# Halo products on four parts of TensorE's array, last samples stored in the last stage

## The chip, the cores and the metric

The kernel runs on all 8 cores of one Trainium2 chip. Every core works on its own share of the images and channels, and the time is that of the slowest core in device microseconds. The kernel before takes 2737.48 us (median of 3 runs, 2735.57 to 2942.56).

## The reference, cut to what matters

The program is a chain of four image layers over a batch of 32 images with 16 channels of 64 x 64 pixels: a patch and window attention (L0), a layer that computes offsets by a 3x3 convolution, samples nine places of every pixel bilinearly and weighs them (L1), and two residual blocks of two 3x3 convolutions each (L2, L3). The change touches the end of L1 and all of L2 and L3:

```python
# L1, end: nine samples of each pixel, weighed and summed over the places, plus bias
#   y[b, h, w, c] = sum_k samples[..., c, k] * W_ws[c, k] + b_ws[c],  then added to the layer's input
def _conv2d_same(x, w, b):
    y = jax.lax.conv_general_dilated(x, w, window_strides=(1, 1), padding=((1, 1), (1, 1)),
                                     dimension_numbers=('NCHW', 'OIHW', 'NCHW'))
    return y + b[None, :, None, None]
# L2 and L3, each:  x = x + conv2(relu(conv1(x)))
```

## The kernel before, in words

Six stages follow each other, and each ends with a barrier of all engines: three of L0 (to about 1400 us), `offset_planes` (the offsets' convolution, stored to DRAM as planes and signs), `sample_and_weigh` (the longest, tensors `smp_...`) and `finish_images` (tensors `fin_...`).

`offset_planes` also loads what the later stages hold in the tensors `ready_...`. Its SP queue issues the loads of its input in 8 groups; behind the third group (`READY_AT`, L1290) stand the loads of the constants, among them the convolutions' weights `ready_conv_band` and `ready_conv_halo`. ACT stores each group's planes and signs (L1353, L1356), and before it writes a buffer of that group again it waits for the store of three groups earlier.

`sample_and_weigh` walks over 32 pairs (two images of one channel). For each pair TensorE, ACT, GpSimd (POOL) and VectorE (DVE) sample all places; DVE copies the result (L1912), separates it into two tiles (L1919, L1923), and in the next pair's turn SP stores them: `centre_v` (L1676), eight pieces of `value_off` and eight of `value_sym` (L1684), then four small ones (L1688). The stored samples are read again in 32 units of 4 x 128 x 144 numbers. A unit is loaded by SP (`taken`, and `x_in` with the lines of the input), multiplied with the weights on POOL, reduced on DVE, turned by TensorE, and added to the input on DVE into `ready_mixed_image`, the input of L2. Pairs 17 to 31 carry one unit each (units 0 to 14). After pair 31 SP stores the last pair and waits for it before the stage ends (`store(PAIRS - 1)`, `samples_written(PAIRS)`).

`finish_images` does the other 17 units and the 16 convolutions (4 images of this core x 4 layers, in the order of `CONVS`: images 0 and 1 through all four layers, then images 2 and 3). An image stands in 128 lanes: 8 row phases x 16 channels, the phases by `phase_lane`, so that all even phases stand in lanes 0 to 63 and all odd ones in 64 to 127. One convolution is, on TensorE: three products with the `band` weights, 128 lanes to 128 lanes (one for each column shift `dx`, L2149), and six with `halo` weights, 128 lanes to 32 (L2152 into lanes 0 to 31, L2154 into 96 to 127), which carry what comes from the neighbouring group of rows. A float32 product of this kind shows as two records in the trace. After each convolution TensorE turns up to two units (L2136). ACT does bias and relu of even layers (L2167), DVE bias and addition of odd ones (L2198), besides the reduction (L2191) and the final addition of the units (L2181), and SP stores each finished image.

Of the kernel before, what the change touches and what calls it, by code (L numbers as in the profile page):

```python
# [14 lines left out]
PAD = SIDE + 2  # L15
# [1437 lines left out]
def weighed_early():  # L1453

    per_channel = BATCH // PAIR
    return OWN_CH * per_channel - (per_channel + 1)


class Ready:


    def __init__(self, nc, ctx):
# [17 lines left out]
        self.conv_band = sb("conv_band", [FULL, 4, TAPS, FULL])  # L1480
        self.conv_halo = sb("conv_halo", [FULL, 4, 2, TAPS, QUARTER])
# [35 lines left out]
    def loads(self, ins):  # L1517
# [8 lines left out]
            (self.ident[:], ins["identity"]), (self.b_col[:], ins["b_ws"]), (self.conv_band[:], ins["conv_band"]),  # L1526
            (self.conv_halo[:], ins["conv_halo"]), (self.conv_bias[:], ins["conv_bias"])]
# [6 lines left out]
def sample_and_weigh(nc, own, residual, planes, signs, samples, ready):  # L1534
# [3 lines left out]
    with ExitStack() as ctx:  # L1538
# [40 lines left out]
        DELAY = IN_C + 1  # L1579
        assert UNITS * OWN == PAIRS  # L1580
# [9 lines left out]
        centre_v = sb("centre_v", [SIDE, PAIR, SIDE])  # L1590
        value = sb("value", [FULL, COLS])
        value_off = sb("value_off", [FULL, COLS])
        value_sym = sb("value_sym", [FULL, COLS])
# [16 lines left out]
        off_stored, rest_stored = sem("off_stored"), sem("rest_stored")  # L1610
        REST = 16 * (1 + FIELD)
        SPLITS = 3
        SIDES = 2 * GROUP
        OFF = 16 * 2 * SIDES
# [45 lines left out]
        def unit_of(q):  # L1660

            return q - DELAY if q >= DELAY else None

# [4 lines left out]
        def _(sp):  # L1668
# [4 lines left out]
            def store(q):  # L1673
# [4 lines left out]
                for t, first in ((value_off, 0), (value_sym, FIELD + 1)):  # L1678
                    for r in range(GROUP):
                        fields = samples[c, first:first + FIELD, b.start + r // 2, :].rearrange(  # L1680
                            "m (k h s e x) -> s e m k h x", h=2, s=2, e=2, x=HALF)
                        for s in range(2):
                            lane = r * QUARTER + 8 * s
                            sp.dma_start(fields[s, r % 2], t[lane:lane + 8, :].rearrange("p (h x) -> p h x", h=2)  # L1684
                                         ).then_inc(off_stored, 16)
# [5 lines left out]
            flat = samples.rearrange("c k b x -> (c k b x)").rearrange("(u t p k) -> u p t k", t=UNIT, p=FULL, k=TERMS)  # L1691

# [4 lines left out]
            def load_unit(u, s):  # L1697
                sp.dma_start(taken[s][:], flat[bass.ds(u, 1)].rearrange("u p t k -> (u p) t k")).then_inc(taken_loaded[s], 16)
                sp.dma_start(x_in[s][:].rearrange("p r w -> p (r w)"),
                             residual[u // UNITS * CH:(u // UNITS + 1) * CH, u % UNITS * UNIT_ROWS:(u % UNITS + 1) * UNIT_ROWS, :]  # L1700
                             .rearrange("c (t r) w -> t c (r w)", r=TWO)).then_inc(x_loaded[s], 16)

            def body(q, slot, before, after, unit):
# [4 lines left out]
                if unit is not None:  # L1708
                    sp.wait_ge(residual_laid, PHASES * 16)

                    since(sp, y_done, unit - 1)
                    samples_written(q - 1)
                    load_unit(unit, 1 - slot)
# [18 lines left out]
            store(PAIRS - 1)  # L1732
            samples_written(PAIRS)
# [137 lines left out]
        def _(dve):  # L1871
# [67 lines left out]
            def sum_terms(u, t):  # L1939
                if t % 2 == 0:  # L1940
                    dve.wait_ge(terms_done, 2 * u + t // 2 + 1)
                if t == 0:

                    if u:
                        dve.wait_ge(line_done, lines_by((u + DELAY - 1) * STEPS + CENTRE_AT))
# [3 lines left out]
            def finish_unit(u, s, turned):  # L1949
                dve.wait_ge(x_loaded[s], (uses(u, s) + 1) * 16)  # L1950
                for r in range(TWO):
                    last = dve.scalar_tensor_tensor(
                        mixed_image[r * UNIT_P:(r + 1) * UNIT_P, u // UNITS, 1 + u % UNITS, 1:1 + SIDE],
                        turned[:, r, :], b_col[:, 0:1], x_in[s][:, r, 1:1 + SIDE], ALU.add, ALU.add)
                last.then_inc(y_done, 1)
# [7 lines left out]
        def _(pool):  # L1963
# [20 lines left out]
            def body(q, slot, before, after, unit):  # L1984
                for p in range(STEPS):
                    if p in TERM_AT and unit is not None:
                        make_terms(unit, 1 - slot, TERM_AT.index(p))
# [46 lines left out]
def phase_lane(r):  # L2034

    return r % 2 * (ROW_PHASES // 2 * CH) + r // 2 * CH


def finish_images(nc, residual, samples, ready, out, y_stored):
# [3 lines left out]
    with ExitStack() as ctx:  # L2043
# [12 lines left out]
        UNIT_ROWS = UNIT * TWO  # L2056
        UNITS = SIDE // UNIT_ROWS
        FIRST, LAST = weighed_early(), OWN * UNITS
        SLOTS, SUM_RING = 6, 4
        band, halo, bias, x = ready.conv_band, ready.conv_halo, ready.conv_bias, ready.mixed_image  # L2060
        inner, block_out = (sb(n, [FULL, OWN, GROUP_ROWS + 2, PAD]) for n in ("inner", "block_out"))
        y = sb("y", [FULL, OWN, COLS])
        taken = [sb(f"taken{s}", [FULL, UNIT, TERMS]) for s in range(SLOTS)]
        x_in = [sb(f"x_in{s}", [UNIT_P, TWO, PAD]) for s in range(SLOTS)]
# [5 lines left out]
        taken_loaded, x_loaded = ([sem(f"{n}{s}") for s in range(SLOTS)] for n in ("taken_loaded", "x_loaded"))  # L2070
# [8 lines left out]
        UNITS_AFTER = [[FIRST]] + [[u for u in (FIRST + 2 * c - 1, FIRST + 2 * c) if u < LAST] for c in range(1, len(CONVS))]  # L2079

        EVEN, ODD = ([c for c in CONVS if c[0] % 2 == odd] for odd in range(2))

# [9 lines left out]
        def loads_of(u, s):  # L2092
            return len(range(FIRST + (s - FIRST) % SLOTS, u + 1, SLOTS))

# [7 lines left out]
        def _(sp):  # L2102
            flat = samples.rearrange("c k b x -> (c k b x)").rearrange("(u t p k) -> u p t k", t=UNIT, p=FULL, k=TERMS)
            for u in range(FIRST, LAST):
                s, i = u % SLOTS, u // UNITS

                since(sp, unit_done, u - SLOTS - FIRST + 1)
                sp.dma_start(taken[s][:], flat[u]).then_inc(taken_loaded[s], 16)
                sp.dma_start(x_in[s][:].rearrange("p r w -> p (r w)"),
                             residual[i * CH:(i + 1) * CH, u % UNITS * UNIT_ROWS:(u % UNITS + 1) * UNIT_ROWS, :]  # L2110
                             .rearrange("c (t r) w -> t c (r w)", r=TWO)).then_inc(x_loaded[s], 16)
# [6 lines left out]
        def _(pool):  # L2118
            for u in range(FIRST, LAST):
                n, s = u - FIRST, u % SLOTS  # L2120
                pool.wait_ge(taken_loaded[s], loads_of(u, s) * 16)

                since(pool, sums_done, n - 1)
                pool.tensor_tensor(terms[n % 2][:].rearrange("p (t c) k -> p t (c k)", t=UNIT), taken[s][:],
# [4 lines left out]
        def _(pe):  # L2129
            pe.wait_ge(pads_zero, 4)  # L2130
            def turn(u):
                n = u - FIRST
# [6 lines left out]
            for k, (layer, i) in enumerate(CONVS):  # L2139
                if layer:  # L2140
                    wait_finished(pe, layer - 1, i)
                else:

                    since(pe, unit_done, (i + 1) * UNITS - FIRST)
                if k >= RING:
                    wait_finished(pe, *CONVS[k - RING])
                a, t = acc[k % RING], source[layer]
                for dx in range(TAPS):
                    pe.matmul(a[:], band[:, layer, dx, :], t[:, i, 1:1 + GROUP_ROWS, dx:dx + SIDE],  # L2149
                              start=dx == 0, stop=False, skip_group_check=True)  # L2150
                for dx in range(TAPS):
                    pe.matmul(a[0:QUARTER, :], halo[:, layer, 0, dx, :], t[:, i, 0:GROUP_ROWS, dx:dx + SIDE],  # L2152
                              start=False, stop=dx == TAPS - 1, skip_group_check=True)
                    last = pe.matmul(a[FULL - QUARTER:FULL, :], halo[:, layer, 1, dx, :],  # L2154
                                     t[:, i, 2:2 + GROUP_ROWS, dx:dx + SIDE],
                                     start=False, stop=dx == TAPS - 1, skip_group_check=True)
                last.then_inc(conv_done, 1)
                for u in UNITS_AFTER[k]:
                    turn(u)
# [11 lines left out]
        def _(dve):  # L2171
# [4 lines left out]
            def finish_unit(u):  # L2176
                n, s, i = u - FIRST, u % SLOTS, u // UNITS
                dve.wait_ge(turned_done, n + 1)
                dve.wait_ge(x_loaded[s], loads_of(u, s) * 16)
                for r in range(TWO):  # L2180
                    last = dve.scalar_tensor_tensor(x[r * UNIT_P:(r + 1) * UNIT_P, i, 1 + u % UNITS, 1:1 + SIDE],  # L2181
                                                    turned[n % SUM_RING][:, r, :], ready.b_col[:, 0:1], x_in[s][:, r, 1:1 + SIDE],
# [3 lines left out]
            def sum_unit(u):  # L2186
                n = u - FIRST
# [13 lines left out]
            for u in UNITS_AFTER[0]:  # L2201
                sum_unit(u)
                finish_unit(u)
            for u in UNITS_AFTER[1]:
                sum_unit(u)
            for k, (layer, i) in enumerate(CONVS):
                if k:
                    for u in UNITS_AFTER[k + 1] if k + 1 < len(CONVS) else []:
                        sum_unit(u)
                if layer % 2:  # L2210
                    add_inputs(k)
                if k:
                    for u in UNITS_AFTER[k]:
                        finish_unit(u)
# [150 lines left out]
```

## Time and profile before

| | |
|---|---|
| median of 3 runs | 2737.48 us |
| the profiled execution, its own time | 2744.64 us |
| its span (slowest core, 7) | 2742.9 us |
| spans of the 8 cores | 2692.5 to 2742.9 us |
| TensorE busy on core 7 | 2493.4 us (91%) |
| VectorE, ScalarE, GpSimd busy | 60%, 53%, 33% |
| mean DMA rate | 109 GB/s |

Each row of the views below gives a start in microseconds from the start of the span, or a stretch, and what was done there. SPq, ACTq and POOLq are the engines' queues that issue transfers. An idle time in brackets stands before the work of its row, with what ended it.

### The profile page before, as it was taken

The page shows a single profiled execution, that of the slowest core. Times are in us where ns is not written, and L with a number is a line of the kernel's source. Part 1 is how long each engine was busy: PE and PEld are TensorE (multiplying, and loading weights), DVE is VectorE, ACT ScalarE, POOL GpSimd, SP SyncE. Part 2 cuts the span into 40 slices and gives each one's busy share as a digit, 9 for nine tenths or more (in the row PEclk, how much of TensorE's full clock was granted, in tenths as well). Part 3 has the DMA queues.
Part 4 walks back from the last instruction along what each step waited for, and adds up shares of the span by engine and source line. Part 5 has one row for each costly group of instructions (what it writes and reads, how often), then busy time and mean ns, then how long its engine had stood idle before and what let it go on. Part 6 is the DMA issues. An engine that isn't in the chain of part 4 may idle for free. (4 is left out here: it accounts for less than half of the span.)

```text
span 2742.9 us, 53125 instructions; the slowest of 8 cores (2692.5 to 2742.9 us)
## 1 busy us (share of the span) xinstructions
PE 2493.4 (91%) x20484; PEld 1323.2 (48%) x20484; DVE 1637.6 (60%) x2588; ACT 1450.0 (53%) x1782; POOL 905.6 (33%) x1248
## 2 busy tenths in 40 slices
PE   1888889999999969889968499999999999999969
PEld 0333348888888848677832133333333333333322
DVE  7143316666655656555645466666666777777742
ACT  2243432222212223333313599999999999999920
POOL 1111111100001100000033466666666666666631
PEclk9999999999999989999989699999999999999989
DMA  7898870222211468999569221111111111111121
GB/s 214 261 302 275 296 217 13 54 46 43 44 39 39 135 151 236 220 256 258 166 145 300 91 38 26 26 26 27 26 25 31 36 35 35 35 36 36 32 64 42
DMA packets 234994, 300.20 MB, mean 109 GB/s; under 512 B 113732, under 2 KB 183512, under 8 KB 215768
## 3 DMA queue, kind: packets, MB, share of 16 engines
q1 hardware_dynamic: 202968, 251.54, 32.6%
q10 hardware_dynamic: 25600, 23.55, 3.2%
q0 software_dynamic: 6176, 21.72, 3.0%
q8 instruction: 164, 2.69, 0.4%
q14 instruction: 86, 0.70, 0.1%
HBM read 249.05 MB, written 46.68 MB: 108 GB/s over the span
## 5 line engine op out<-in xcount | busy, mean ns | idle before, releaser
L1862 ACT ACTIVATE smp_away<-smp_t 128x1024 int32<-128x1024 f32 (+1 forms) x1056 | 1008.2, 1012 | 64.1 <-PE smp_t L1771 44.8
L1873 DVE SCALAR_TENSOR_TENSOR smp_picked<-smp_away,smp_line 128x512 f32<-128x512 int32 x1024 | 657.7, 683 | 320.6 <-PE smp_line L1805 314.3
L1972 POOL TENSOR_SCALAR smp_near<-smp_away 128x512 f32<-128x512 int32 (+1 forms) x1056 | 672.2, 639 | 392.3 <-ACT smp_away L1862 372.0
L1805 PE MATMUL smp_line<-smp_near,ready_image 64*64 64x512 f32 (+1 forms) x4352 | 546.6, 576 | 1.6 <-DVE smp_picked L1873 0.5
L1767 PE MATMUL smp_t<-ready_coords,ready_spread 64*64 64x512 bf16 x2048 | 406.3, 390 | 39.8 <-PEq L37 38.1
L1771 PE MATMUL smp_t<-ready_coords,ready_spread 64*64 64x512 bf16 x2048 | 402.2, 390 | 0.0
L1826 PE MATMUL smp_value_ps<-smp_picked,ready_fold 128*32 128x256 f32 x4096 | 327.2, 391 | 0.8 <-DVE smp_picked L1873 0.8
L671 PE MATMUL att_proj<-feats_coarse,att_w_coarse 128*128 128x512 f32 x768 | 306.0, 398 | 8.3 <-DMA att_bias_rows<-in_conv_w_b_dram 8.3
L673 PE MATMUL att_proj<-feats_fine,att_w_coarse 128*128 128x512 f32 x768 | 300.2, 391 | 0.0
L672 PE MATMUL att_proj<-feats_coarse,att_w_fine 128*128 128x512 f32 x768 | 299.7, 390 | 0.0
L1767 PEld LDWEIGHTS smp_t<-ready_coords,ready_spread 64*64 64x64 bf16 x2048 | 112.9, 105 | 378.4 <-issue 185.3
L316 PE MATMUL fr_v_ps<-fr_slots,fr_wx 128*128 128x512 f32 x512 | 235.4, 613 | 37.4 <-ACT fr_wx L361 23.2
L1120 ACT ACTIVATE late_rows_coarse<-late_rows 128x2048 fp32r<-128x2048 f32 x60 | 113.6, 1913 | 225.3 <-PE exp_acc L1068 121.3
L896 POOL TENSOR_TENSOR att_w_fine<-w_ring,att_w_coarse 128x1024 fp32r<-128x1024 f32 x24 | 58.5, 2440 | 492.8 <-ACT att_w_coarse L755 492.8
L860 DVE SCALAR_TENSOR_TENSOR att_conv<-att_v_pad,att_tap,att_conv 128x480 f32<-128x480 f32 (+1 forms) x256 | 214.9, 839 | 9.0
L1826 PEld LDWEIGHTS smp_value_ps<-smp_picked,ready_fold 128*32 128x32 f32 x4096 | 80.6, 108 | 288.7 <-issue 249.7
L1153 DVE TENSOR_TENSOR late_rows_fine<-late_rows,late_rows_coarse 128x2048 fp32r<-128x2048 f32 x60 | 136.3, 2291 | 122.3 <-ACT late_rows_coarse L1120 122.3
L316 PEld LDWEIGHTS fr_v_ps<-fr_slots,fr_wx 128*128 128x128 f32 x512 | 96.7, 195 | 166.1 <-issue 116.0
L671 PEld LDWEIGHTS att_proj<-feats_coarse,att_w_coarse 128*128 128x128 f32 x768 | 144.9, 189 | 37.1 <-DMA att_bias_rows<-in_conv_w_b_dram 9.1
L673 PEld LDWEIGHTS att_proj<-feats_fine,att_w_coarse 128*128 128x128 f32 x768 | 144.6, 188 | 31.3
L672 PEld LDWEIGHTS att_proj<-feats_coarse,att_w_fine 128*128 128x128 f32 x768 | 145.0, 189 | 28.4
L1805 PEld LDWEIGHTS smp_line<-smp_near,ready_image 64*64 64x64 f32 x4352 | 144.0, 131 | 29.0 <-DVE smp_picked L1873 20.8
(214 smaller groups left out, 2793.4 us busy)
## 6 DMA issues: line engine op xcount, KB each, us to landing
fr_slots<-in_Wv_w_dram SPq DMA_DIRECT2D x64, 1024.0 KB, 7.6
late_rows<-in_Wout_w_dram SPq DMA_DIRECT2D x64, 1024.0 KB, 8.7
planes<-off_out ACTq DMA_DIRECT2D x8, 1536.0 KB
ready_coords<-planes SPq DMA_DIRECT2D x256, 48.0 KB
attended<-exp_lines ACTq DMA_DIRECT2D x32, 264.0 KB, 14.6
off_x_in<-attended SPq DMA_DIRECT2D x16, 528.0 KB
w_ring<-in_pool_pixels_dram SPq DMA_DIRECT2D x16, 512.0 KB, 5.2
fr_x<-in_tokens_dram POOLq DMA_DIRECT2D x16, 512.0 KB, 9.3
```

Source lines behind the costliest of these rows:

```text
L316: last = pe.matmul(v_ps[j][:], wx[g % WX_RING][:, c, :], slots[k % RING][:, at:at + COLS], start=g == 0 and c == 0, stop=g == GROUPS - 1 a ...
L671: pe.matmul(proj[a][:], w_coarse[a][:, c, :], feats_coarse[:, j, c, :], start=c == 0, stop=False)
L672: pe.matmul(proj[a][:], w_fine[a][:, c, :], feats_coarse[:, j, c, :], start=False, stop=False)
L673: last = pe.matmul(proj[a][:], w_coarse[a][:, c, :], feats_fine[:, j, c, :], start=False, stop=c == KC - 1)
L860: link(dve.scalar_tensor_tensor(acc, src, tap[:, t:t + 1], acc, ALU.mult, ALU.add))
L1767: pe.matmul(t[half * SIDE:(half + 1) * SIDE, 0, :], spread[0:XROW, 0, half * SIDE:(half + 1) * SIDE], pixels[0:XROW, at * n:(at + 1) * n], ...
L1771: last = pe.matmul(t[half * SIDE:(half + 1) * SIDE, 1, :], spread[XROW:FULL, 0, i * SIDE:(i + 1) * SIDE], pixels[XROW:FULL, k * n:(k + 1) ...
L1805: last = pe.matmul(line[half * SIDE:(half + 1) * SIDE, 0:n], image[slot][i * SIDE:(i + 1) * SIDE, :], rhs, start=True, stop=True)
L1826: last = pe.matmul(value_ps[r * QUARTER:(r + 1) * QUARTER, at], fold[:, row, :], picked[(2 * g + i) % (2 * GROUP)][:, e * HALF:(e + 1) * H ...
L1862: act.activation(away[step % AWAY_RING][:, :, 0:n], t_ps[s][:, :, 0:n], ACT.Abs, scale=ONE).then_inc(away_done, 1)
L1873: dve.scalar_tensor_tensor(to, by, ONE, line, ALU.subtract, ALU.mult).then_inc(picked_done, 1)
L1972: pool.tensor_scalar(near[w % X_RING][:, 0:n], away[step % AWAY_RING][:, 0, 0:n], -1.0 / ONE, 1.0, ALU.mult, ALU.add).then_inc(weight_done, 1)
```

## The change

- Weights: `conv_band` and `conv_halo` (768 and 384 KB) become one tensor `conv_taps` (1920 KB), in two versions, one for even and one for odd images. It is loaded by SP at the end of the loop of `sample_and_weigh`, no longer in `offset_planes`; `finish_images` waits for it (`taps_loaded`).
- Layout: in odd images the lane halves are swapped (`phase_lane(r, swapped)`; the host swaps them back).
- Halo products: each reads only the 64 lanes that hold its neighbouring row, so it uses 64 x 32 of the array. Convolutions go in couples, one of an even and one of an odd image; for each `dx` the two halo products of the one and the two of the other are issued one after another. They use four distinct groups of 32 columns, two of them with rows 0 to 63 and two with rows 64 to 127.
- Units: they are weighed in the order in which their samples are complete (`unit_order`), from pair 10 on. So 22 are in the loop, 10 in the last stage. Unit 22 (complete after pair 30) is loaded before the stage ends, the nine others after the last pair is stored.
- The stores of the last pair move into `finish_images`: `centre_v`, `value_off` and the small ones on SP, the eight of `value_sym` on POOL. The last stage's zeroing of the padding is waited for from the second layer on only.

```diff
-        DELAY = IN_C + 1
+        ORDER, FIRST_AT = unit_order(), first_unit_at()
...
             pairs(sp, body)
-            store(PAIRS - 1)
-            samples_written(PAIRS)
+            sp.dma_start(ready.conv_taps[:], conv_taps).then_inc(taps_loaded, 16)
+            for n, u in enumerate(weighed_late()):
+                sp.dma_start(last_of.x_in[:, n].rearrange("p r w -> p (r w)"), unit_lines(residual, u)).then_inc(last_of.x_loaded, 16)
+            samples_written(PAIRS - 1)
+            for n, u in enumerate(weighed_late()):
+                if last_pair_of(u) < PAIRS - 1:
+                    sp.dma_start(last_of.taken[:, n], unit_samples(samples, u)).then_inc(last_of.taken_loaded[n], 16)
...
+            def band(k, layer, i, steps):
+                for dx in steps:
+                    last = pe.matmul(acc[k % RING][:], taps[:, layer, i % 2, dx, 0:FULL], source[layer][:, i, 1:1 + GROUP_ROWS, dx:dx + SIDE],
+                                     start=dx == 0, stop=k % 2 == 1 and dx == TAPS - 1, skip_group_check=True)
+                return last
+
+            def edges(k, layer, i, dx):
+                for first in range(2):
+                    row = 0 if first else ROW_PHASES - 1
+                    near = phase_lane(ROW_PHASES - 1 - row, i % 2) // SIDE * SIDE
+                    to = phase_lane(row, i % 2) // QUARTER * QUARTER
+                    shift = 2 if row else 0
+                    last = pe.matmul(acc[k % RING][to:to + QUARTER, :], taps[near:near + SIDE, layer, i % 2, dx, FULL:],
+                                     source[layer][near:near + SIDE, i, shift:shift + GROUP_ROWS, dx:dx + SIDE],
+                                     start=False, stop=k % 2 == 0 and dx == TAPS - 1, skip_group_check=True)
+                return last
+
+            pe.wait_ge(taps_loaded, 16)
+            for k in range(0, len(CONVS), 2):
+                (layer, i), (_, j) = CONVS[k:k + 2]
+                begin(k, layer, i)
+                band(k, layer, i, range(TAPS))
+                for n in BETWEEN.get(k, []):
+                    turn(n)
+                begin(k + 1, layer, j)
+                band(k + 1, layer, j, range(1))
                 for dx in range(TAPS):
...
+                    last = edges(k, layer, i, dx)
+                    edges(k + 1, layer, j, dx)
                 last.then_inc(conv_done, 1)
-                for u in UNITS_AFTER[k]:
-                    turn(u)
+                for n in UNITS_AFTER[k]:
+                    turn(n)
+                band(k + 1, layer, j, range(1, TAPS)).then_inc(conv_done, 1)
+                for n in UNITS_AFTER[k + 1]:
+                    turn(n)
```

TensorE at the start of the last stage, before (`fin_acc0` is the accumulator of image 0, `fin_acc1` of image 1; 32x512 are halo products):

```order
L2149 MATMUL fin_acc0<-ready_mixed_image,ready_conv_band 128x512 x3
L2152 MATMUL fin_acc0<-ready_mixed_image,ready_conv_halo 32x512
L2154 MATMUL fin_acc0<-ready_mixed_image,ready_conv_halo 32x512
...
L2136 MATMUL fin_turned0<-ready_ident,fin_sums0 64x128
L2149 MATMUL fin_acc1<-ready_mixed_image,ready_conv_band 128x512 x3
```

And in the changed kernel:

```order
L2213 MATMUL fin_acc0<-ready_mixed_image,ready_conv_taps 128x512 x3
L2213 MATMUL fin_acc1<-ready_mixed_image,ready_conv_taps 128x512
L2223 MATMUL fin_acc0<-ready_mixed_image,ready_conv_taps 32x512 x2
L2223 MATMUL fin_acc1<-ready_mixed_image,ready_conv_taps 32x512 x2
...
L2213 MATMUL fin_acc1<-ready_mixed_image,ready_conv_taps 128x512 x2
L2198 MATMUL fin_turned0<-ready_ident,fin_sums0 64x128
L2213 MATMUL fin_acc2<-fin_inner,ready_conv_taps 128x512 x3
```

The halo products of both images stand together, behind the first band product of the second image, and the unit turned after the first convolution is now turned after the second.

SP's queue around the end of the loop, before:

```order
L1671 DMA ready_side<-signs 8x8x64 x8
L1676 DMA samples<-smp_centre_v 64x2x64
L1684 DMA samples<-smp_value_off 4x4x256 x8
L1684 DMA samples<-smp_value_sym 4x4x256 x8
L1688 DMA samples<-smp_value 2x64 x4
L1538 UNCONDITIONAL_BRANCH
L2101 UNCONDITIONAL_BRANCH
L2108 DMA fin_taken<-samples 128x4x144
```

And in the changed kernel (`L1596` ends the loop's stage, `L2157` begins the last one):

```order
L1724 DMA ready_side<-signs 8x8x64 x8
L1777 DMA ready_conv_taps<-in_conv_taps_dram 128x3840
L1779 DMA last_x_in<-residual 64x1x132 x10
L1783 DMA last_taken<-samples 128x4x144
L1596 UNCONDITIONAL_BRANCH
L2157 UNCONDITIONAL_BRANCH
L2160 DMA samples<-last_centre_v 64x2x64
L2163 DMA samples<-last_value_off 4x4x256 x8
L2167 DMA samples<-last_value 2x64 x4
L2172 DMA last_taken<-samples 128x4x144 x9
```

The last pair's stores stand behind the stage's end, and eight of them have left SP for POOL's queue, ahead of its products:

```order
L2183 DMA samples<-last_value_sym 4x4x256 x8
L2188 TENSOR_TENSOR fin_terms<-last_taken,ready_w_all 128x576 x10
```

## Rows read from the trace of the kernel before

**Rows 1.** Chain of waits at the end: start, duration, engine, tensor, line.

```profile
2711.70 2.77 PE fin_acc L2149 x6
2714.48 0.55 PE fin_acc L2152
2715.03 0.42 PE fin_acc L2152
...
2717.18 2.77 PE fin_acc L2149 x6
...
2739.12 0.75 DVE fin_y L2198
```

**Rows 2.** Timeline between the loop and the last stage: start, duration, engine, line.

```profile
2614.90 5.68 SPq L1671 DMA_DIRECT2D ready_side<-signs  x8
2625.43 0.64 PE L1826 MATMUL smp_value_ps<-smp_picked,ready_fold 128*32 128x256 f32 x8 [0.84 <-DVE smp_picked L1873]
2627.59 0.69 DVE L1923 SCALAR_TENSOR_TENSOR smp_value_off<-smp_value,smp_value_sym 128x512 f32<-128x512 f32 x1
2628.98 5.11 SPq L1684 DMA_DIRECT2D samples<-smp_value_off  x8
2640.55 1.35 SPq L1688 DMA_DIRECT2D samples<-smp_value  x4
2643.78 0.40 SPq L2108 DMA_DIRECT2D fin_taken<-samples  x1
2645.25 5.49 PE L2149 MATMUL fin_acc<-ready_mixed_image,ready_conv_band 128*128 128x512 f32 x6 [19.18 <-DVE fin_block_out L2174]
```

**Rows 3.** Stretches of TensorE: stretch, length, busy, granted clock, DMA share, GB/s.

```profile
2628.00:2630.00 2.00, 0.00 (x0) 1.00 0.07 16
2630.00:2632.00 2.00, 0.00 (x0) 0.55 0.10 25
```

**Rows 4.** One instruction of each pair on VectorE: pairs 15, 16, then 26, 27.

```profile
2081.15 0.28 DVE L1885 COPY smp_centre_v<-smp_line 64x128 f32<-64x128 f32 x1
2114.54 0.28 DVE L1885 COPY smp_centre_v<-smp_line 64x128 f32<-64x128 f32 x1
...
2452.47 0.28 DVE L1885 COPY smp_centre_v<-smp_line 64x128 f32<-64x128 f32 x1
2486.20 0.28 DVE L1885 COPY smp_centre_v<-smp_line 64x128 f32<-64x128 f32 x1
```

**Rows 5.** Timeline of `offset_planes`: the second half of TensorE's work.

```profile
1452.55 53.41 PE L1320 MATMUL off_raw<-off_x_in,off_band 128*32 128x512 f32 x480 [7.13 <-DMA off_x_in<-attended]
```

**Rows 6.** Stretches of all engines: busy, then clock, DMA share and GB/s.

```profile
1080.00:1300.00 220.00, 200.41 (x863) 164.37 (x861) 125.38 (x97) 73.91 (x44) 4.84 (x9) 0.95 0.92 242
1440.00:1500.00 60.00, 52.87 (x480) 14.51 (x476) 29.68 (x32) 17.76 (x28) 24.00 (x9) 0.94 1.02 305
```

**Rows 7.** Issues of transfers: KB each, median us to landing.

```profile
late_rows<-in_Wout_w_dram SPq DMA_DIRECT2D x58, 1024.0 KB, 8.7
```

**Rows 8.** Timeline of TensorE in the loop: products on four parts.

```profile
1600.24 0.64 PE L1826 MATMUL smp_value_ps<-smp_picked,ready_fold 128*32 128x256 f32 x8
1601.05 1.03 PE L1805 MATMUL smp_line<-smp_near,ready_image 64*64 64x512 f32 x8
```

**Rows 9.** VectorE in the last stage: an addition, two finished units, two sums.

```profile
2665.54 0.75 DVE L2198 SCALAR_TENSOR_TENSOR fin_block_out<-fin_acc,ready_conv_bias,ready_mixed_image 128x512 f32<-128x512 f32 x1 [2.78 <-PE fin_acc L2154]
2666.21 1.16 DVE L2181 SCALAR_TENSOR_TENSOR ready_mixed_image<-fin_turned,ready_b_col,fin_x_in 64x64 f32<-64x64 f32 x4
2667.40 1.41 DVE L2191 TENSOR_REDUCE fin_sums<-fin_terms 128x64 f32<-128x576 f32 x2
```

**Rows 10.** Tiles `w_ring` and `fin_taken`: count, min/median/max ns, then landing.

```profile
L245 POOL DMA_DIRECT2D w_ring<-fr_qk x16: 489/489/519, 100.9 to 108.2; - x16
...
L2124 POOL TENSOR_TENSOR fin_terms<-fin_taken,ready_w_all x17: 1420/1427/1438, 2648.9 to 2688.0; 128x576 f32<-128x576 f32 x17
...
DMA to landing us min/median/max: 3.7/3.8/4.6
```

More of the change, by code:

```diff
@@ L1578, in sample_and_weigh @@
         UNITS = SIDE // UNIT_ROWS
-        DELAY = IN_C + 1
-        assert UNITS * OWN == PAIRS
+        ORDER, FIRST_AT = unit_order(), first_unit_at()
+        assert all(last_pair_of(ORDER[n]) <= FIRST_AT + n - 2 for n in range(PAIRS - FIRST_AT))
         UNIT_P = UNIT * CH
@@ L1660, in unit_of @@
         def unit_of(q):
-            return q - DELAY if q >= DELAY else None
+            return q - FIRST_AT if q >= FIRST_AT else None
         def uses(u, s):
@@ L1712, in body @@
                     samples_written(q - 1)
-                    load_unit(unit, 1 - slot)
+                    load_unit(unit, unit % 2)
                 if after:
@@ L1986, in body @@
                     if p in TERM_AT and unit is not None:
-                        make_terms(unit, 1 - slot, TERM_AT.index(p))
+                        make_terms(unit, unit % 2, TERM_AT.index(p))
                     near_step(q, p)
@@ L2055, in finish_images @@
         UNIT_P = UNIT * CH
[L2056 to L2060, printed above, removed]
+        UNITS = SIDE // (UNIT * TWO)
+        LATE = weighed_late()
+        LAST_PAIR = OWN_CH * BATCH // PAIR - 1
+        SUM_RING = 4
+        taps, bias, x = ready.conv_taps, ready.conv_bias, ready.mixed_image
         inner, block_out = (sb(n, [FULL, OWN, GROUP_ROWS + 2, PAD]) for n in ("inner", "block_out"))
         y = sb("y", [FULL, OWN, COLS])
-        taken = [sb(f"taken{s}", [FULL, UNIT, TERMS]) for s in range(SLOTS)]
-        x_in = [sb(f"x_in{s}", [UNIT_P, TWO, PAD]) for s in range(SLOTS)]
+        sym_stored = sem("sym_stored")
+        taken, x_in, taken_loaded, x_loaded = last_of.taken, last_of.x_in, last_of.taken_loaded, last_of.x_loaded
+        off_stored, rest_stored = last_of.off_stored, last_of.rest_stored
         terms = [sb(f"terms{s}", [FULL, UNIT * CH, PLACES]) for s in range(2)]
@@ L2137, in turn, with begin @@
                              ).then_inc(turned_done, 1)
-            for k, (layer, i) in enumerate(CONVS):
+            def begin(k, layer, i):
                 if layer:
                     wait_finished(pe, layer - 1, i)
+                    pe.wait_ge(pads_zero, 4)
                 else:
-                    since(pe, unit_done, (i + 1) * UNITS - FIRST)
+                    since(pe, unit_done, units_of(i))
                 if k >= RING:
                     wait_finished(pe, *CONVS[k - RING])
-                a, t = acc[k % RING], source[layer]
-                for dx in range(TAPS):
[L2149 to L2156, printed above, removed]
-                last.then_inc(conv_done, 1)
-                for u in UNITS_AFTER[k]:
-                    turn(u)
```

192 lines of the change are left out of this document (110 added, 82 removed).

## The prediction, made blind

> **What bounds the kernel now.** I read four views in order. The chain of waits [rows 1] shows the end: TensorE alone, convolution after convolution. One starts at 2711.70 and the next at 2717.18, so it takes 5.47 us: six band records in 2.77, then a first pair of halo records in 0.55 and five more in 0.42 to 0.43 each. Counted in slots of about 0.43 us (one float32 record of 512 columns; two halo records share a slot) that is 12 slots, 5.13 us, and 0.34 for the two changes between band and halo. DVE's last sum stands 0.03 us behind the last product, and from there to the end are 3.83 us (2739.09 to the span's 2742.9).
>
> The timeline at the boundary [rows 2] shows that TensorE ends the loop at 2626.07 and begins the last stage at 2645.25. In between DVE works to 2628.28, SP issues 21 stores to 2641.90, and the stage's end waits for them. The granted clock falls meanwhile [rows 3]: full (2.4 GHz) at 2628 to 2630, 0.55 on average in the next 2 us, that is mostly at the lower level of 1.2 GHz. So the first six band records take 5.49 us, not 2.84, and the last stage starts 2.65 us poorer. From 2645.25 to the last product at 2739.09 are 93.84 us.
>
> The loop before that is periodic [rows 4]: 33.39 us between two pairs without a unit, 33.73 to 33.75 with one. And in `offset_planes` TensorE waits 7.13 us for its input [rows 5] while the DMA engines are full, share 1.02 at 305 GB/s [rows 6].
>
> **The change part by part**, on core 7, the slowest.
>
> 1. *Start of the last stage.* With the stores gone from the stage's end, its last work is DVE's at 2628.28 or SP's. SP finishes `ready_side` at 2620.58 [rows 2], then issues the weights (about 0.5 us), ten `x_in` at about 0.55 (33 KB each, as one of the stores takes 0.64) and one unit: to about 2627.3, so DVE is last. The barrier costs what lies between SP's last store, landed about 2642.8, and 2643.78: 1 us. Then TensorE could start at 2629.3, without the zeroing that delayed it by 1.4 us before. But it waits for the weights, 1920 KB = 1.97 MB, issued at 2620.7. At 242 GB/s, the rate of the stretch that loads 1024 KB pieces [rows 6], they take 8.1 us, with about 1.5 to begin and land: 2630.5. Bounds: 2629.3 (transfer hidden) and 2638.1 (two landings of 8.7 us [rows 7] one after the other). I take 2630.5, since nothing else of weight is under way. Start: **-14.75 us**.
>
> 2. *Clock.* TensorE is idle 4.4 us in place of 19. Before, the clock fell about 4 us after its last work [rows 3], so I expect a short slow stretch still: 2.2 us, between 0 and the 2.65 of before.
>
> 3. *Halo products.* A couple of convolutions has 12 band slots and, if all four halo products of one `dx` run at once, 6 halo slots in place of 12: 18 x 0.427 + 0.34 = 8.03 us, before 10.94. The trace has no 64 x 32 product. The nearest rows [rows 8] are eight records 64*64 in 1.03 us and eight 128*32 (256 columns) in 0.64: four parts at once, two slots and a fill. Bounds for the couple: 8.03, and 10.6 with only two at once (24 slots, 0.34). I take 8.03, as these rows have 64 rows and 32 columns, though not together. Eight couples: 64.2 us.
>
>  What the rows show has one gap: products in different row halves write to different tensors there (`smp_line`, one for each image). Here the two halo products of one image lie in different row halves and accumulate in one bank, on different lanes. The Trainium skill (TensorEngine Tiling (Array Packing), Gotcha 1: PSUM Pressure) says that different row tiles cannot access the same PSUM bank simultaneously. No row here shows it. By that rule the gain of this part is nothing; by the column groups being distinct it is whole. I hold the second likelier, and the first is a rival below.
>
> 4. *Units on TensorE and DVE in the last stage.* Ten turns cost 0.8 us (two of them lengthen a convolution in the chain by 0.15). TensorE now also waits for DVE at three places around the couple of layer 3 (images 0 and 1). After its halo products DVE does an addition 0.75, four half units 1.16 and two sums 1.41 [rows 9] = 3.3 us, while TensorE has two turns and four band slots, 2.05: 1.3 us lost. Then DVE adds, finishes two, sums two, finishes two, 4.5 us in all, against a band of 2.6 and two turns: another 1.3. With 0.5 at the couple before: **3.1 us**. DVE's order puts these in a row; bounds 0 and 6.
>
>  The stores of the last pair run beside this. SP: centre 0.64, eight `off` 5.11, to 2635.0; POOL: eight at 0.49 [rows 10], from 2629.3 to 2633.2. Both have landed by 2637 or so, small ones 1.35, landed by 2640.5, then nine loads landing after 3.8 [rows 10]: 2644.3 to about 2649. POOL multiplies at 1.43 each, so the second unit (the first of the nine) has its sum by 2646.5. TensorE asks for it behind the third couple's halo products, at 2630.5 + 2 x 8.03 + 6.3 + 2.2 = 2655. There are 8 us to spare. What waits behind SP's wait for the stores is the nine loads and the images' stores; behind POOL's eight transfers its first product, whose sum TensorE wants at 2640.7 and gets at 2635.5. Also hidden.
>
>  The last stage from first to last product: 64.2 + 2.2 + 0.8 + 3.1 = 70.3, against 93.84: **-23.5 us**.
>
> 5. *Seven more units in the loop*: 7 x 0.35 [rows 4] = **+2.45 us**. Both bounds lie close, as fifteen periods show the same.
>
> 6. *Weights gone from `offset_planes`*: 1152 KB = 1.18 MB less where the DMA engines are full: at 305 GB/s 3.9 us, and two issues of SP (0.5 each) ahead of TensorE's input. TensorE's wait [rows 5] can shrink, and the later stores, on which ACT waits, move up as well. Bounds: 0 (another transfer takes the place) and 7.1 (the whole wait). I take **-4 us**, the bytes' own time.
>
> 7. The tail of 3.83 us stays. The new layout itself adds no instruction: band products, bias, additions keep their number and shapes.
>
> Sum: -14.75 - 23.5 + 2.45 - 4.0 = **-39.8 us**. The profiled execution took 2744.64 us with a span of 2742.9, so it would give 2704.8; it lies 7.2 above the median of 2737.48, which would become **2698 us**, 1.5% faster.
>
> **Rivals.**
>
> - *Only two halo products at once.* Two halo products of one image lie in different row halves and in one bank, and the second waits for the first. 8 x 6 x 0.427 = 20.5 us come back: 2698 + 20.5 = 2718. For it: no row has two row halves in one bank. Against it: four column groups run at once [rows 8], and here each has its own. This is the rival that the Trainium skill's page TensorEngine Tiling (Array Packing) speaks for.
> - *The weights come late.* 1.97 MB on one queue, ahead of `x_in` and the stores; at two landings of 8.7 us [rows 7] the stage starts at 2638.1, 7.6 later, and the gain in `offset_planes` may be less than 4: about 2708. For it: one wait is removed and another put in its place at the same spot. Against it: the DMA engines are nearly idle there, share 0.10 [rows 3].
> - *On the other side: the four halo products run one after another.* TensorE would not keep 64 x 32 parts apart, and each product takes its own slots: 12 x 2 x 0.427 = 10.25 us in a couple instead of 2.56, 7.7 more, eight times 61.5: 2698 + 61.5 = 2759, slower by 0.8%. It decides from a halo part of 2.56 + 39.8 / 8 = 7.5 us in a couple. Against it: before, two 128*32 halo products already share a slot, and 64*64 products run four at once [rows 8].
> - *More than thought*: full clock, no waits for DVE, all 7.1 us in `offset_planes`: 2.2 + 3.1 + 3.1 better, 2690.
>
> **How the numbers follow.** Forecast (four at once, weights by about 2631): 0.70, within 2690 to 2708. Two at once 0.15, late weights 0.10, one after another 0.03, something larger in my favour 0.02. The predicted time is 2698. The range takes in the best case with a few microseconds of run to run difference, and the case of two at once: 2685 to 2720. About 2% (55 us) is what a measurement of this kernel can tell from no change: faster by more needs a time below 2682.7, slower by more one above 2792.2. Nearly all cases lie between: faster 0.05, same 0.93, slower 0.02.
>
> **What would show it.** In the changed profile: halo records of one `dx` starting within a few hundredths of a microsecond of each other, eight records to some 0.85 us, and couples of 8.0 to 8.3 us (two at once: 10.6). First band product near 2626.5 + 4.4 on the shifted axis, that is some 4 to 5 us after the loop's last product. Periods of 33.74 us from pair 10 on. TensorE's second wait in `offset_planes` near 3 us. Waits for DVE of 1 to 1.5 us behind the couple of layer 3. The prediction is wrong if TensorE waits for the weights beyond 6 us, if turning units waits for POOL or for a load, or if a couple takes over 9 us.

## The result and the profile after

The changed kernel takes 2705.26 us (median of 5 runs) against 2738.89 before (median of 5). In some executions of either kernel the cores of one die are granted a lower clock and take some per cent longer, so the ratio leaves these executions out, and where one die was like that in a profiled execution only the cores of the other one (0 to 3) are compared. The ratio is 0.9861, with a 95% interval of 0.9835 to 0.9888: 38 us faster (31 to 45), where 39.8 were forecast. The time lies inside the forecast range, and the gain is clear of zero but under the 2% that the prediction took as its limit, as it expected. The profiled execution has a span of 2694.3 us on the slowest core.

The trace tells more than the total, since the stages can be compared core by core. The table has the mean of the 8 cores in one execution of each kernel, from the starts of the first and last TensorE records of each stage (the last column ends with the span). The gap therefore contains the last record of the loop, 0.3 us: TensorE's idle time on core 7 is 4.12 us in place of 19.18.

| us | to the offsets' first product | offsets' stage, to the loop's first product | loop | gap to the last stage | last stage to the end |
|---|---|---|---|---|---|
| before | 1384.8 | 134.1 | 1081.3 | 19.4 | 97.3 |
| changed | 1375.2 | 132.7 | 1083.5 | 4.4 | 75.0 |
| difference | -9.6 | -1.4 | +2.2 | -15.0 | -22.3 |
| forecast | 0 | -4.0 | +2.45 | -14.75 | -23.5 |

The last four differences make -36.5 us. The first is in code that the change did not touch, and it is the run's own: in two further executions of the changed kernel that point lay at 1381.2 and 1384.8 (cores 0 to 3), and in four kernels of the experiments below, which have the same code up to there, at 1378.2 to 1408.8. So the two spans (2742.9 and 2694.3) flatter the change by about ten microseconds.

Chain of waits in the changed kernel, one halo block and the band products around it (start, duration, what):

```profile
2631.83 1.29 PE fin_acc L2213 x3
2633.12 2.71 PE fin_acc L2223 x24
2635.82 4.49 PE fin_acc L2213 x10
```

24 halo records now take 2.71 us; before, one convolution alone had 6 slots of halo products, 2.7 us [rows 1]. The timeline of TensorE shows a whole couple, and what follows where units are turned:

```profile
2629.52 3.60 PE L2213 MATMUL fin_acc<-fin_inner,ready_conv_taps 128*128 128x512 f32 x8
2633.05 2.78 PE L2223 MATMUL fin_acc<-fin_inner,ready_conv_taps 64*32 64x512 f32 x24
2635.76 1.99 PE L2213 MATMUL fin_acc<-fin_inner,ready_conv_taps 128*128 128x512 f32 x4
2637.58 3.60 PE L2213 MATMUL fin_acc<-fin_block_out,ready_conv_taps 128*128 128x512 f32 x8
...
2655.16 0.30 PE L2198 MATMUL fin_turned<-ready_ident,fin_sums 128*64 128x128 f32 x1 [0.40 <-DVE fin_sums L2277]
2655.82 0.30 PE L2198 MATMUL fin_turned<-ready_ident,fin_sums 128*64 128x128 f32 x1 [0.36 <-DVE fin_sums L2277]
...
2660.20 1.13 PE L2213 MATMUL fin_acc<-ready_mixed_image,ready_conv_taps 128*128 128x512 f32 x2 [0.90 <-DVE ready_mixed_image L2268]
```

From 2629.52 to 2637.58 is one couple, 8.06 us, where two convolutions took 10.94 before. How many halo records are under way at once is seen by short stretches of this one line (stretch, length, TensorE busy and records in it, weight loads, clock, DMA share, GB/s):

```profile
2633.15:2633.45 0.30, 0.30 (x4) 0.05 (x7) 1.00 1.11 346
2634.15:2634.30 0.15, 0.15 (x4) 0.00 (x0) 1.00 1.12 357
2635.50:2635.80 0.30, 0.30 (x4) 0.00 (x0) 1.00 1.13 340
```

Four at the beginning, in the middle and at the end. All eight halo blocks on all eight cores show the same six slots of four. The boundary of the loop and the last stage, which answers to [rows 2]:

```profile
2613.59 0.64 PE L1876 MATMUL smp_value_ps<-smp_picked,ready_fold 128*32 128x256 f32 x8 [0.84 <-DVE smp_picked L1923]
2615.75 0.69 DVE L1973 SCALAR_TENSOR_TENSOR last_value_off<-last_value,last_value_sym 128x512 f32<-128x512 f32 x1
2609.11 7.47 SPq L1779 DMA_DIRECT2D last_x_in<-residual  x10
2616.62 0.48 SPq L1783 DMA_DIRECT2D last_taken<-samples  x1
2618.31 0.64 SPq L2160 DMA_DIRECT2D samples<-last_centre_v  x1
2618.36 6.59 PE L2213 MATMUL fin_acc<-ready_mixed_image,ready_conv_taps 128*128 128x512 f32 x8 [4.12 <-PEq L37]
```

DVE is done at 2616.44, SP issues its last transfer until 2617.10, and 1.2 us later the last stage begins. The weights' load was issued at 2608.49 and landed after 7.8 us, so they were there (issues of transfers: KB, us to landing):

```profile
ready_conv_taps<-in_conv_taps_dram SPq DMA_DIRECT2D x1, 1920.0 KB, 7.8
```

The clock fell all the same (stretches of TensorE, columns as in [rows 3]):

```profile
2616.00:2618.00 2.00, 0.00 (x0) 0.85 0.32 95
2618.00:2620.00 2.00, 1.64 (x2) 0.50 0.73 202
2622.00:2624.00 2.00, 2.00 (x4) 0.50 0.24 53
```

### The profile page after: what moved, and what is told of

It is laid out like the page before. It is cut to its first block and busy times, and to the rows that moved or that the text cites. A ratio compares the mean times of both kernels' runs of the same rounds, so it can differ in the third digit from the quotient of the medians.

```text
span 2694.3 us, 53160 instructions; the slowest of 8 cores (2649.1 to 2694.3 us)
## 1 busy us (share of the span) xinstructions
PE 2493.8 (93%) x20484; PEld 1329.7 (49%) x20484; DVE 1639.8 (61%) x2609; ACT 1453.8 (54%) x1782; POOL 910.2 (34%) x1263
## 5 line engine op out<-in xcount | busy, mean ns | idle before, releaser
L316 PE MATMUL fr_v_ps<-fr_slots,fr_wx 128*128 128x512 f32 x512 | 258.6, 666 | 14.9 <-DMA fr_slots<-in_Wv_w_dram 9.4
L316 PEld LDWEIGHTS fr_v_ps<-fr_slots,fr_wx 128*128 128x128 f32 x512 | 105.9, 212 | 155.7 <-issue 133.5
```

What stands on the lines that cost most here:

```text
L316: last = pe.matmul(v_ps[j][:], wx[g % WX_RING][:, c, :], slots[k % RING][:, at:at + COLS], start=g == 0 and c == 0, stop=g == GROUPS - 1 a ...
```

## Experiments

The stages of the other kernels are told in the columns of the table above (means over the 8 cores unless said otherwise).

### Halo products image by image

```diff
                 for dx in range(TAPS):
                     last = edges(k, layer, i, dx)
-                    edges(k + 1, layer, j, dx)
                 last.then_inc(conv_done, 1)
+                for dx in range(TAPS):
+                    edges(k + 1, layer, j, dx)
```

> The changed kernel, only the order of the halo products in a couple differs: the six of the first image, then the six of the second, not alternating by dx. My theory: column groups decide what runs at once. The two halo products of one image (distinct columns, distinct row halves, one bank) still share a slot, as before the change, so a couple has 12 halo slots in place of 6: 8.06 + 2.56 = 10.6 us each, the last stage 71.8 + 20.5 = 92 us from first to last product, and the time about 20 us above the changed kernel (2705), that is about 2725. Rival, that two row halves can't write one bank at the same time: each halo product of an image then waits for the other, 24 slots, couples of 15.7 us, and about 2766.

Neither size came. The last stage took 81.9 us in place of 75.0, 6.9 more and not 20.5 or 61; the ratio to the kernel before is 0.9888 (0.9824 to 0.9952), which can't be told from the changed kernel's. The 24 halo records of a couple take 3.59 us on the chain, two slots more than 2.71:

```profile
2650.30 3.59 PE fin_acc L2223 x24
2653.89 5.35 PE fin_acc L2213 x12
```

The stretches of that line show where the two slots are (columns as above):

```profile
2650.30:2650.60 0.30, 0.30 (x2) 0.07 (x4) 1.00 1.12 353
2651.30:2651.45 0.15, 0.15 (x4) 0.00 (x0) 1.00 1.10 327
2652.20:2652.35 0.15, 0.15 (x4) 0.00 (x0) 1.00 1.14 330
2653.65:2653.85 0.20, 0.20 (x2) 0.00 (x0) 1.00 0.36 110
```

Two records at once in the first two slots, four in the middle four, two in the last two: 4 + 16 + 4 = 24. One image has only two parts of the array, so four at once from the third slot on means that products of the second image run beside the first image's second and third `dx`, although they stand behind them in the program. TensorE reached past products whose part was busy to ones whose part was free. The records don't name their part, but a second sign agrees: the record that reports the first image's halo products done starts 2.18 us after the block's first, which is in the sixth slot. By the end of that slot 20 records have started; twelve are the first image's, so eight are the second's. All 64 blocks of this run (eight on each core) have these counts.

The wait between row halves that the rival supposes did not happen. In the first two slots the two records at once are those of one image, in two row halves and one bank. Four at once, in a couple with two banks, also leave no arrangement without two row halves in one bank.

### Lane halves not swapped

```diff
-def phase_lane(r, swapped):
-    return (r + swapped) % 2 * (ROW_PHASES // 2 * CH) + r // 2 * CH
+def phase_lane(r, swapped):
+    return r % 2 * (ROW_PHASES // 2 * CH) + r // 2 * CH
```

(and the targets of the units' additions and the host's reordering accordingly)

> The changed kernel with the lane halves not swapped in odd images: the four halo products of a dx then lie on only two parts of the array (rows 64 to 127 with columns 0 to 31, rows 0 to 63 with columns 96 to 127), two on each. Issue order, couples and the 64-row products stay. My term of 20.5 us for four at once against two: halo products of a couple take 12 slots (5.1 us) and not 6, a couple 10.6 and not 8.06 us, the stretch from the last stage's start to the end about 75.0 + 20.5 = 95.5 us. Rival, after the experiment that issued them image by image lost only 7 us: TensorE reaches ahead to products of free parts, so little depends on order or place, and it is +7 us or less. Two parts for 24 records leave no way below 12 slots, so I hold the first: 95.5, and whole kernel about 20 us slower than the changed one.

The last stage took 95.1 us on cores 0 to 3, and 75.3 for the changed kernel run beside it: +19.8, the forecast term. The halo block of a couple is 5.34 us, 12 slots (timeline of TensorE, core 0):

```profile
2690.32 5.34 PE L2223 MATMUL fin_acc<-fin_inner,ready_conv_taps 64*32 64x512 f32 x24
2695.59 1.99 PE L2213 MATMUL fin_acc<-fin_inner,ready_conv_taps 128*128 128x512 f32 x4
```

So the four parts are worth 20 us, and the swap is what gives them; giving up the order of issue alone cost 7. Whether the swap would do without the cut to 64 lanes was not tried: in [rows 8] products of 128 rows on four column groups run at once as well.

### Last pair's stores before the stage's end

```diff
             pairs(sp, body)
...
-            samples_written(PAIRS - 1)
+            store(PAIRS - 1)
+            samples_written(PAIRS)
```

(and none in the last stage)

> The changed kernel, but the last pair's stores are all on SP before the loop's stage ends, as before the change. Theory: TensorE's idle time between the loop and the last stage goes back from 4.4 to about 18 us (21 issues of about 13 us and their landing; a little less than the 19.4 of before, since the zeroing isn't waited for), and the clock's slow stretch stays at 3 us. So +13 to +14 us, about 2719. The units' waits in the last stage fall slightly, as their samples are there from the start. Rival: the stores' landing is what holds the first units in the changed kernel as well, so moving them costs only what the first couple would wait, +5 us or less.

The gap became 18.8 us, from 4.4: +14.4. The last stage is as long as before the edit (75.1), so the stores' landing had held nobody there. Ratio 0.9933 (0.9877 to 0.9989). The rival falls. Timeline of core 0:

```profile
2573.70 0.63 SPq L1729 DMA_DIRECT2D samples<-last_centre_v  x1
2585.87 1.12 SPq L1737 DMA_DIRECT2D samples<-last_value  x4
2589.51 2.90 PE L2199 MATMUL fin_acc<-ready_mixed_image,ready_conv_taps 128*128 128x512 f32 x3 [18.06 <-PEq L37]
```

### Convolution weights loaded early

```diff
+            (self.conv_taps[:], ins["conv_taps"]),
...
-            sp.dma_start(ready.conv_taps[:], conv_taps).then_inc(taps_loaded, 16)
...
-            pe.wait_ge(taps_loaded, 16)
```

> The changed kernel, but the 1920 KB of convolution weights are loaded with the other constants in the offsets' stage, not at the end of the loop. If the stage pays for every byte (my prediction's term, 305 GB/s), the stretch from its first product to the loop's first product grows from a mean over the cores of 132.7 us to about 139. If most of the transfer is hidden there (kernel before: 1152 KB more than the changed one, and only 1.4 us longer on the mean of the cores), it grows by 2 to 3 us. At the other end the last stage starts no earlier than 4.2 us after the loop's last product, since the weights had already landed about 1 us before it began: gain there 0.6 us at most (one issue less on SP). Whole kernel: +2 to +6 us by both.

The offsets' stage took 138.8 us, +6.1: with 1920 KB it pays nearly what the bytes would at 305 GB/s (6.4). The gap fell to 3.7 us, the same on every core: SP now ends before DVE, since its ten `x_in` take 5.5 us without the large transfer beside them, and 7.5 with it (core 7; the row of the changed kernel stands above):

```profile
2601.63 5.52 SPq L1779 DMA_DIRECT2D last_x_in<-residual  x10
```

The ratio is 0.9876 (0.9823 to 0.9928).

### The kernel before, only its weights moved

```diff
-            (self.conv_band[:], ins["conv_band"]), (self.conv_halo[:], ins["conv_halo"]),
...
+            sp.dma_start(ready.conv_band[:], ins["conv_band"]).then_inc(weights_loaded, 16)
+            sp.dma_start(ready.conv_halo[:], ins["conv_halo"]).then_inc(weights_loaded, 16)
             store(PAIRS - 1)
```

> The kernel before, with only its convolution weights (768 and 384 KB) moved: loaded at the end of the loop, ahead of the last pair's stores, not in the offsets' stage. If the offsets' stage pays for every byte: -4 us from its first product to the loop's first (134.1 on the mean of the cores before). If they are mostly hidden: -1.4 us, as between the two kernels. The last stage begins after the same 19 us as before plus 1 us of issues; the weights have long landed. Whole kernel: 0 to -3 us.

The offsets' stage: 133.0 us on all cores (132.1 on cores 0 to 3), against 134.1 before. So the 1152 KB are worth about 1 to 2 us there and not 4. The single cores scatter more than that, from 127.1 to 135.5 us (changed kernel: 128.7 to 136.9), so a difference of 1 us is not sure. The gap (19.5) and the last stage (97.0) stayed. The totals gave no ratio.

Where the gain went shows when that stage is split at TensorE's last product (means of the 8 cores):

| us | weights loaded there | to the last product | behind it |
|---|---|---|---|
| before | 1152 KB | 95.7 | 38.4 |
| weights early | 1920 KB | 100.0 | 38.8 |
| changed | none | 90.9 | 41.9 |
| its two repetitions | none | 90.1, 90.8 | 43.1, 42.8 |
| before, weights moved | none | 90.0 | 43.1 |

TensorE's part does shrink by 5 us without the weights, and so does its wait for the input, on core 7 from 7.13 [rows 5] to 2.54:

```profile
1408.88 53.41 PE L1320 MATMUL off_raw<-off_x_in,off_band 128*32 128x512 f32 x480 [2.54 <-DMA off_x_in<-attended]
```

But the part behind it grows by 4. That part ends with the stores of ACT's last groups. ACT's pace does not hang on TensorE's input there (timeline of ScalarE, core 7, changed kernel: the first operation of the fourth group, then the last one of the fifth, its stores and the first one of the sixth):

```profile
1446.82 0.32 ACT L1341 ACTIVATE off_sign<-off_raw,off_bias 128x64 bf16<-128x64 f32 x1 [12.74 <-DMA signs<-off_out]
...
1463.90 1.08 ACT L1348 ACTIVATE off_out<-off_dist 128x1024 bf16<-128x1024 f32 x1
1469.45 0.37 ACTq L1353 DMA_DIRECT2D planes<-off_out  x1
1469.85 2.60 ACTq L1356 DMA_DIRECT2D signs<-off_out  x4
1472.62 0.32 ACT L1341 ACTIVATE off_sign<-off_raw,off_bias 128x64 bf16<-128x64 f32 x1 [7.64 <-issue]
```

For each group ACT works 4.4 us, waits 4.5 until DVE and POOL have finished the group (`part3_done`), and issues five stores in 3 to 5 us. That is 12 to 14 us, and TensorE needs only 10.5 for a group. In front of the fourth group a wait for an earlier store comes on top; its whole idle time there, 12.74 us, was 13.25 before. From the first to the last of the eight stores of planes there are 95.4 us before and 95.3 in the changed kernel on core 7; on the mean of the cores 94.9 before, 93.9 with the weights moved, and 92.8, 94.1 and 94.4 in the changed kernel and its repetitions. TensorE finishes earlier, and the stage's end waits for ACT.

Why 1920 KB cost 6 us and 1152 KB only 1 is seen at the same place in the kernel with the weights loaded early. There ACT's wait before the fourth group is 12.3 to 20.5 us and ends with TensorE on all eight cores, and TensorE in turn waits for its input (core 7):

```profile
1433.27 53.55 PE L1320 MATMUL off_raw<-off_x_in,off_band 128*32 128x512 f32 x480 [16.37 <-DMA off_x_in<-attended]
1440.54 0.32 ACT L1341 ACTIVATE off_sign<-off_raw,off_bias 128x64 bf16<-128x64 f32 x1 [20.52 <-PE off_raw L1320]
```

So there TensorE's input was late enough to become the bound.

### Clock kept up over the gap

```diff
             fold_step(PAIRS - 1, FOLD_SEQ[-1])
+            for n in range(3):
+                pe.matmul(line_ps[0][:], ident[:], near[0][:], start=True, stop=True)
```

> The changed kernel with three more products of 128 x 512 float32 on TensorE right after the loop's last one, into a bank that nobody reads; they compute nothing that is used. They take 6 records x 0.43 = 2.6 us of the 4.1 us in which TensorE is idle. Theory: the clock fell because of that idle time; now the idle rest is 1.5 us and the first eight band records of the last stage take 3.6 us and not 6.6, 3.0 us less. Rival: the clock falls all the same (or the start of the last stage is moved by the three products, which end at about 2617 where VectorE ends at 2616.4): 0 to -1 us.

The first eight band records took 3.67 us in place of 6.59, and the granted clock stayed at 1.00 in the stretches around the start. The last stage took 73.1 us instead of 75.0: -1.9 on the mean (-2.9 on core 7), since in the changed kernel the same eight records take 5.07 to 6.60 us, by core. The start did not move (gap 4.5). The ratio, 0.986 (0.9734 to 0.9986), can't show it. Timeline of TensorE, core 7:

```profile
2631.77 2.84 PE L1899 MATMUL smp_line<-smp_near,ready_ident 128*128 128x512 f32 x6
2636.07 3.67 PE L2215 MATMUL fin_acc<-ready_mixed_image,ready_conv_taps 128*128 128x512 f32 x8 [1.45 <-PEq L37]
```

And stretches of TensorE there (columns as in [rows 3]):

```profile
2634.00:2636.00 2.00, 0.61 (x2) 1.00 0.44 119
2636.00:2638.00 2.00, 1.94 (x5) 1.00 0.61 178
```

### A combined version

It has the three products, the units' input lines loaded one in each pair of the loop, and another spread of the turned units:

```diff
-        UNITS_AFTER = {1: [0], 4: [1], 5: [2, 3], 6: [4, 5], 7: [6, 7]}
+        UNITS_AFTER = {1: [0], 3: [1, 2], 4: [3], 5: [4, 5], 6: [6], 7: [7]}
```

> The changed kernel with three edits: three products that keep TensorE busy after the loop (as in the experiment before it), the ten loads of the units' input lines issued one in each pair of the loop, not in a row at its end, and the units spread otherwise over the couples (1 and 2 after the fourth convolution, so that fewer stand at the couple of layer 3). Expected: first slow stretch gone (-3.0 us), last stage starting about 0.7 us earlier as SP is no longer the last to finish, TensorE's waits for DVE 1.4 us in place of 2.1: about -4 us against the changed kernel, 0.15%, below what the runs can tell but readable in the trace: last stage 68 us from first to last product in place of 71.8. Rival: the transfers added to the loop's turns or the new order make new waits, and nothing is left.

> The changed kernel with the three edits of the combined version, once more, as its first runs fell on a disturbed chip. Last stage 72.5 us against 75, start of the last stage 4.3 us after the loop: 2.6 to 3 us (0.1%) below the changed kernel, which these runs can't tell apart by the total.

The last stage took 72.5 us on cores 0 to 3 both times, against 75.3 for the changed kernel run beside it: 2.8 us less, and the gap 4.3 against 4.7. Of these 3.2 us some 2 are the clock's, by the experiment before; how the rest divides was not tried. The medians, 2813.78 and 2810.11 us beside 2785.74 and 2793.9 for the changed kernel, can't be compared, so the trace is the only evidence that it is better; it is not shown by times. One wait for DVE stayed, 1.15 us ahead of the tenth convolution.

### The changed kernel again

> The changed kernel once more, as a control on the chip of this call. All theories: 0.986 of the time before, within 0.003. If the first product of the offsets' stage (code that the change did not touch before it) again comes some 10 us earlier on the mean of the cores than the kernel before's 1384.8 us, then it has to do with the change; if it scatters by that much, it is the run.

> The changed kernel once more beside the others of this call. 0.986 of the time before; offsets' stage near 133 us on the mean of the cores, of which about 90 to TensorE's last product and 43 behind it; last stage 75 us.

On cores 0 to 3 the stages were 133.3 and 133.9, 1083.4 and 1083.2, 4.6 and 4.7, 75.3 and 75.3 us: the offsets' stage repeats within 1.2 us of the table, the other three within 0.3. The offsets' first product came at 1381.2 and 1384.8, so the 10 us of the first profile have nothing to do with the change. The totals gave no ratio.

## Why the prediction came out right, and where it did not

- *Start of the last stage*, -14.75 forecast, -15.0 measured. The size was right, the reason wrong, so the match is luck. I let the weights end the wait, at 2630.5 on the scale of before. They landed before the stage began, and what ended last was SP: its ten `x_in` took 7.47 us, 0.75 each and not 0.55, and with the load of the unit SP finished 0.66 us behind DVE. Without the weights beside them the same ten took 5.52, the 0.55 each that I had, and the gap was 0.7 us shorter. So the transfer did cost something here, in SP's issues and not by landing late; the rival of late weights fell.
- *Halo products*, couple 8.03 forecast, 8.06 measured; without the swap +19.8 where I had 20.5. The two rivals, two at once and one after another, did not happen. For the first I had used the Trainium skill's TensorEngine Tiling (Array Packing), Gotcha 1: PSUM Pressure, by which different row tiles cannot access the same bank at once. The measurement decides: row halves that write distinct lanes of one bank ran at once.
- *Clock*: 2.2 forecast, 3.0 measured on core 7 (6.59 - 3.60), about 1.9 on the mean. TensorE's 4.1 idle microseconds were enough for the fall, as the 4 us between its last work and the fall in [rows 3] said.
- *Waits for DVE*: 3.1 forecast, 2.1 measured (1.2 for sums in four places, 0.9 for the last addition). The places are those foreseen. The term is smaller, as at the couple of layer 3 DVE's addition, finishing and two sums took 3.03 us (2652.74 to 2655.77) and not 3.3, and TensorE turned the first sum while DVE made the second.
- *Turns*: 0.8 forecast, about 2 measured. The stretch from first to last product on core 7 was 71.8 us and not 70.3. Take off eight couples of 8.06, 3.0 for the clock and 2.1 of waits, and 2.2 are left for the ten turned units and the changes around them. I had counted most of them as hidden.
- *Seven units more in the loop*: 2.45 forecast, 2.2 measured.
- *Weights gone from the offsets' stage*: -4 forecast, -1.4 measured, -1 to -2 when moved alone. This is the step that failed. I had named ACT's stores as moving up with TensorE's input. They are what bounds that stage, and they hardly moved (95.4 and 95.3 us from the first to the last on core 7), as ACT's own 12 to 14 us for each group set their pace. The wait of 7.13 us that I read [rows 5] belonged to an engine that had time: on core 7 it shrank to 2.54, as I had said it would, and the stage still took 136.9 us after 134.1.
- The whole: 39.8 forecast, 38 measured (31 to 45). By stages it was 36.5: the offsets' stage gave 2.6 less than forecast and the last stage 1.2 less, the gap and the loop 0.5 more. The ratio can't tell 36.5 from 39.8, so that the total looks this close shows little of the small terms; the large ones are shown by the stages.

## What to carry to other kernels

Products on few rows and columns share a slot when each has its own part of the array, and run one after another when they have the same: give neighbouring products distinct column groups, if need be by laying out every second image differently, and check by how many records of the line fall in a short stretch. A wait at the end of a stage is moved cheaply into the next stage when the first work there doesn't need it. And a wait of a busy-looking engine is worth its length only if that engine's end sets the stage's end: here 5 us on TensorE came out as 1 to 2.

## What the runs showed of the hardware

- A run of products on two parts, followed by products on two other parts, ran four at once from the third to the sixth of eight slots. In the third slot six records of the first run had not started (twelve, less four done and two running), so TensorE started later products ahead of six earlier records. So the issue order between parts matters less than the parts (7 us against 20).
- Four 64 x 32 products of 512 float32 columns, in two row halves and two banks, run in one slot of 0.45 us per record, as long as a single 128 x 128 one (0.43); each image's two share a bank without a visible wait.
- The transfer of 1920 KB landed in 7.8 us, some 250 GB/s, while the rest of the core moved little. Beside it SP's issues of 33 KB loads took 0.75 us each, without it 0.55.
- TensorE's clock fell to the lower level (0.50) within the 4.1 us between the loop and the last stage, which made eight records take 6.59 us and not 3.67, and it did not fall with 1.45 us of idle time.
